# One-time beginning of a fused kernel: identity loaded first, tokens turned into three PSUM banks, buffer filling reordered between ScalarE and VectorE

### Which function is being tuned?

```python
def layernorm(x, w, b):
    mu = jnp.mean(x, axis=-1, keepdims=True)
    var = jnp.var(x, axis=-1, keepdims=True)
    return (x - mu) * jax.lax.rsqrt(var + EPS) * w + b
...
h = layernorm(x, n1_w, n1_b)
win, pad_hw = window_partition(h, WS)            # 16x16 padded to 28x28, four windows
qkv = win.reshape(bw, N, DIM) @ qkv_w + qkv_b
...
attn = jnp.einsum('bqc,bkc->bqk', q * scale, k)  # + rel_h + rel_w, softmax
out = jnp.einsum('bqk,bkc->bqc', attn, v)
...
t = t + _L1_attn_ref(_ln_t(t), ...)
t = t + _L1_ffn_ref(_ln_t(t), ...)
```

### Which lines change?

The identity is loaded right after the tokens, with a semaphore of its own. TensorE waits for it and for the normalized tokens, and turns all of them without waiting for an eviction: banks 7, 6 and 5. ScalarE evicts these banks ahead of the two buffer fillings, and fills `kae` before `ka`. The 12 operations on the padding of `kae` move from ScalarE to VectorE, behind its work on the value buffer. There VectorE clears only the blocks that stay zero, 3 of 7, in place of the whole buffer.

```diff
@@ sync
             sp.dma_start(xedge, xe[0]).then_inc(ld_x, 16)
+            sp.dma_start(ident[:], c_ident).then_inc(ld_i, 16)
...
-            for dst, src in ((ident[:], c_ident), (bcol[:], bias_cols), (brow[:], bias_rows), (kc, c_keys),
+            for dst, src in ((bcol[:], bias_cols), (brow[:], bias_rows), (kc, c_keys),
                              (kec, c_border), (pt[:, 0, 0, 0:P], c_mask)):
                 sp.dma_start(dst, src).then_inc(ld_c, 16)
@@ vector
             front_split(0, NT + 1)
-            V.memset(room[:, 0:(NT + 3) * HP * VB], 0.0).then_inc(setup_dve, 1)
-
-            dve.wait_ge(setup_dve, 2)
-            for v_ in (ve, vee):
-                V.memset(v_.rearrange("p t a (b c) -> p (t a) b c", c=HD)[:, :, 2:7:4, :], 1.0)
+            blocks = room[:, 0:(NT + 3) * HP * VB].rearrange("p (a b c) -> p a b c", b=7, c=HD)
+            V.memset(blocks[:, :, 1:6:2, :], 0.0)
+            V.memset(blocks[:, :, 2:7:4, :], 1.0)
...
             V.tensor_copy(maskb[:], pt[:, 0, 0, 0:P])
+
+            dve.wait_ge(setup_dve, 1)
+            dve.wait_ge(setup_act, 1)
+            for a in range(HP):
+                for r in (0, 1):
+                    src = slice(32 * (2 * (a // G) + r), 32 * (2 * (a // G) + r) + HD)
+                    V.tensor_scalar(kae[64 * r:64 * r + HD, a, :, EREAL:EKEYS],
+                                    kec[src, EREAL:EKEYS].unsqueeze(1).broadcast_to([HD, 2, EPAD]),
+                                    bcol[src, G + a % G:G + 1 + a % G], None, ALU.add)
+            dve.wait_ge(ld_i, 16)
             V.tensor_copy(identb[:], ident[:]).then_inc(setup_dve, 1)
@@ scalar
-            act.wait_ge(ld_c, 16 * 6)
+            act.wait_ge(ld_c, 16 * 5)
+            for k in range(2):
+
+                act.wait_ge(ln_tr, k + 1)
+                A.activation(xt[:, k, 0:N], ps[:, 7 - k, :], ACT.Identity, scale=bcol[:, N1 + k:N1 + k + 1],
+                             bias=bcol[:, N1 + 2 + k:N1 + 3 + k]).then_inc(ln_xt, 1)
+
+            act.wait_ge(ln_tr_e, 1)
+            for k in range(2):
+                last = A.activation(xt[:, k, N:N + P], ps[:, 5, k * P:k * P + P], ACT.Identity,
+                                    scale=bcol[:, N1 + k:N1 + k + 1], bias=bcol[:, N1 + 2 + k:N1 + 3 + k])
+            last.then_inc(ln_xt_e, 1)
+            A.copy(kae.rearrange("p a i t -> p (a i) t"), kec.unsqueeze(1).broadcast_to([P, 2 * HP, EKEYS]))\
+                .then_inc(setup_act, 1)
             A.copy(ka.rearrange("p a i t -> p (a i) t"), kc.unsqueeze(1).broadcast_to([P, 2 * HP, T]))\
                 .then_inc(setup_act, 1)
-            front_turned(0, NT + 1, N1)
-            A.copy(kae.rearrange("p a i t -> p (a i) t"), kec.unsqueeze(1).broadcast_to([P, 2 * HP, EKEYS]))\
-                .then_inc(setup_act, 1)
...
-            act.wait_ge(setup_dve, 1)
-            for a in range(HP):
-                for r in (0, 1):
-                    src = slice(32 * (2 * (a // G) + r), 32 * (2 * (a // G) + r) + HD)
-                    last = A.activation(kae[64 * r:64 * r + HD, a, :, EREAL:EKEYS],
-                                        kec[src, EREAL:EKEYS].unsqueeze(1).broadcast_to([HD, 2, EPAD]), ACT.Identity,
-                                        bias=bcol[src, G + a % G:G + 1 + a % G])
-            last.then_inc(setup_act, 1)
@@ tensor
-            pe.wait_ge(ld_c, 16 * 6)
-            front_turn(0, NT + 1)
+            pe.wait_ge(ld_i, 16)
+            pe.wait_ge(ln_xn, 1)
+            for k in range(2):
+                for j in range(NT):
+                    last = tr(ps[:, 7 - k, j * P:j * P + P], xn[:, j, k * P:k * P + P], ident[:])
+                last.then_inc(ln_tr, 1)
+            for k in range(2):
+                last = tr(ps[:, 5, k * P:k * P + P], xn[:, NT, k * P:k * P + P], ident[:])
+            last.then_inc(ln_tr_e, 1)
...
             pe.wait_ge(setup_pool, 3)
-            pe.wait_ge(setup_dve, 3)
-            pe.wait_ge(setup_act, 3)
+            pe.wait_ge(setup_dve, 2)
+            pe.wait_ge(setup_act, 2)
             pe.wait_ge(ld_r, 32)
```

More of the change, by code:

```diff
@@ L168, in build @@
         ot0, ot1 = area[:, AREA - 2 * N:AREA - N], area[:, AREA - N:AREA]
-        ld_x, ld_w, ld_c, ld_l2, ld_w2, ld_p, ld_e, ld_q, ld_r = (
-            sem(n) for n in ("ld_x", "ld_w", "ld_c", "ld_l2", "ld_w2", "ld_p", "ld_e", "ld_q", "ld_r"))
+        ld_x, ld_w, ld_c, ld_l2, ld_w2, ld_p, ld_e, ld_q, ld_r, ld_i = (
+            sem(n) for n in ("ld_x", "ld_w", "ld_c", "ld_l2", "ld_w2", "ld_p", "ld_e", "ld_q", "ld_r", "ld_i"))
         setup_dve, setup_pool, setup_act, dve_own, pool_own = (
@@ L530, in _ @@
             front_norm(0, 0, NT + 1)
-            dve.wait_ge(ld_c, 16 * 6)
+            dve.wait_ge(ld_c, 16 * 5)
             V.tensor_scalar(bcol[:, G:2 * G], bcol[:, G:2 * G], HD ** -0.5, None, ALU.mult)
@@ L581, in body_a @@
             def body_a(it, nxt):
+                dve.wait_ge(setup_act, 2)
                 dve.wait_ge(a_k, it * G + 1)
@@ L679, in _ @@
             V.memset(cv.rearrange("p a b c -> p (a b c)"), 1.0).then_inc(setup_dve, 1)
-            dve.wait_ge(setup_dve, 4)
+            dve.wait_ge(setup_dve, 3)
             def front_low(f, used):
@@ L1100, in _ @@
             start_counts(pe, "pe")
-            def front_turn(f, tiles):
-                for k in range(3 if tiles > NT else 2):
-                    front_turn_part(f, k)
             def front_turn_part(f, k, *free):
```

### Where does the old version spend its time?

The page is one execution under the profiler, slowest core; times in us unless marked ns, Lnnn a source line. Parts: engine busy times, 40 slices in busy tenths (PEclk is TensorE's granted clock), DMA queues, the critical chain, the costliest instruction groups (busy, mean ns, idle before and its releaser), DMA issues.

```text
span 884.9 us, 14666 instructions
## 1 busy us (share of the span) xinstructions
PE 822.8 (93%) x5272; PEld 664.9 (75%) x5272; DVE 455.8 (52%) x1005; ACT 469.1 (53%) x961; POOL 185.7 (21%) x257
## 2 busy tenths in 40 slices
PE   1989989979979899998998999999999999999998
PEld 0866766766676578887887678985999679986988
DVE  4888688697787824446663640056102740155001
ACT  5977578568568633336553734445233733455232
POOL 3050041023010022226500450026000450025000
PEclk9999999999999979999998999999999999999999
DMA  7010000000000010001100300000000000000000
GB/s 209 1 29 14 1 19 21 0 11 24 0 1 1 2 39 12 12 13 37 50 1 1 126 1 1 1 18 0 0 0 0 18 0 0 0 18 1 1 1 19
DMA packets 12710, 15.48 MB, mean 17 GB/s; under 512 B 5312, under 2 KB 10560, under 8 KB 12544
## 3 DMA queue, kind: packets, MB, share of 16 engines
q1 hardware_dynamic: 10656, 9.46, 3.5%
q0 software_dynamic: 2016, 5.51, 2.2%
HBM read 13.39 MB, written 1.57 MB: 17 GB/s over the span
## 4 chain that ended last, share of the span: by engine, by line
PE 76%; DVE 10%; ACT 7%; issue 4%; DMA 1%; SPq 1%; POOL 0%; DVEq 0%; ACTq 0%; POOLq 0%
PE ps L222 19%; PE ps L1599 14%; PE ps L1514 6%; PE ps L1241 5%; PE ps L1614 5%; PE ps L1159 4%; PE ps L1333 4%; PE ps L1139 3%; DVE area L284 2%; ACT area L1061 2%; ACT area L946 2%; PE ps L1147 2%; PE ps L1119 1%; PE ps L1539 1%; PE ps L1199 1%
## 5 line engine op out<-in xcount | busy, mean ns | idle before, releaser
L1599 PE MATMUL ps<-area 128*128 128x192 f32 x768 | 127.4, 326 | 0.0
L222 PE MATMUL ps<-xs,ws 128*128 128x512 f32 x460 | 122.1, 416 | 5.7 <-DVE xs L511 3.7
L1599 PEld LDWEIGHTS ps<-area 128*128 128x128 f32 x768 | 124.8, 190 | 2.1 <-issue 0.5
L222 PE MATMUL ps<-ws,wx 128*128 128x512 f32 x480 | 116.1, 397 | 1.3 <-DVE ws L827 1.3
L1087 ACT ACTIVATE area<-ps,bcol 128x512 f32<-128x512 f32 x96 | 65.7, 688 | 86.7 <-PE ps L222 86.7
L838 DVE TENSOR_TENSOR area<-ps,area 128x384 f32<-128x384 f32 x32 | 17.9, 558 | 177.9 <-PE ps L1599 177.8
L222 PEld LDWEIGHTS ps<-xs,ws 128*128 128x128 f32 x460 | 88.0, 197 | 26.0 <-issue 6.6
L222 PEld LDWEIGHTS ps<-ws,wx 128*128 128x128 f32 x480 | 89.2, 188 | 22.7 <-DVE ws L827 3.0
L946 ACT ACTIVATE area<-ps,nm 112x196 f32<-112x196 f32 (+1 forms) x240 | 85.6, 441 | 19.8 <-DVE nm L646 19.8
L423 POOL TENSOR_TENSOR area<-area,dstat 128x512 f32<-128x512 f32 x32 | 38.0, 1197 | 251.5 <-DVE dstat L781 251.5
L646 DVE TENSOR_REDUCE nm<-ps 112x4 f32<-112x784 f32 (+1 forms) x72 | 62.6, 873 | 26.3 <-PE ps L1139 21.3
(11 more groups left out here) (177 smaller groups left out, 1353.4 us busy)
## 6 DMA issues: line engine op xcount, KB each, us to landing
stage<-in_wall POOLq DMA_DIRECT2D x42, 128.0 KB, 2.4
area<-in_w2e SPq DMA_DIRECT2D x1, 2304.0 KB, 8.3
out<-xres SPq DMA_DIRECT2D x4, 384.0 KB, 2.6
xres<-in_x SPq DMA_DIRECT2D x1, 1152.0 KB, 6.8
area<-in_wall SPq DMA_DIRECT2D x2, 512.0 KB, 6.3
area<-in_w2a SPq DMA_DIRECT2D x1, 576.0 KB, 3.8
room<-in_rel SPq DMA_DIRECT2D x4, 128.0 KB, 5.6
xres<-in_x SPq DMA_DIRECT2D x1, 384.0 KB, 3.1
```

The costliest lines, as they stand in the source:

```text
L222: last = mm(out_, l, r, start=n == 0, stop=n == len(pairs) - 1)
L1599: last = mm(ps[:, 4 + b, s * D:s * D + D], hTd[:, m, b * T + s * P:b * T + s * P + P], w2x[:, e * MC + m, :], start=m == 0, stop=m == MC - 1)
```

### How fast was the old version?

| what | before |
|---|---|
| measured time, median of 3 runs | 886.29 us (885.42 to 890.17) |
| the profiled execution's own time | 886.6 us |
| span of the profiled execution | 884.9 us, granted clock 0.988 |
| TensorE matmul busy over the span | 822.8 us (93%) |
| ScalarE, VectorE busy over the span | 469.1 us (53%), 455.8 us (52%) |
| VectorE ends normalizing the tokens | at 10.92 us |
| first turning, 4 matmuls | 11.89 to 13.00 us, after waiting for the last of the six constant loads |
| second and third turning, 4 and 2 matmuls | at 15.35 and 17.34 us |
| VectorE evicts the first keys (L587) | 29.02 to 32.05 us, 4 operations of 16x512, 746 ns each |
| ScalarE evicts queries (L913), then keys (L919) | from 29.05 us, from 30.78 to 36.29 us |
| VectorE's first maxima of scores (L646) | at 45.26 us |

### What was predicted before the run?

The prediction took the prologue as a chain of single steps, not a full TensorE: split some 4.0 us earlier, about 4.0 us kept through the first maxima and the rest, giving 882.3 us, range 880.6 to 884.9.

### Faster or slower?

About level: a run takes 0.49% less time than it did.

| | before | after |
|---|---|---|
| measured time, median of 20 runs each | 886.78 us (885.25 to 890.95) | 882.32 us (880.08 to 886.42) |
| ratio, 95% interval | | 0.9951 (0.9939 to 0.9963) |
| own time of the profiled execution | 886.6 us | 886.42 us |
| its span, its mean granted clock | 884.9 us, 0.988 | 884.7 us, 0.978 |

A forecast was written before the change was run, and what follows sets the result against it.

The forecast's parts named there:

- The turning chain: Prologue, normalized tokens to split: three banks, ScalarE evicting from about 12.1 to 14.9 us, split at about 15.0, 4.0 earlier.
- The loads land in time: Prologue: relative-position and residual loads expected in time, so queries and keys run from about 17.6 us instead of 21.7.
- Queries and keys take 9.39 us again: TensorE behind the split: 9.39 us of continuous work, from about 17.6 to 27.0 us instead of 21.7 to 31.1.
- VectorE's bill: VectorE's prologue list: memsets about 1.7 and 1.2 us, 12 padding operations together about 5 us, free at about 26.8.
- Second position step: TensorE behind VectorE's key evictions, which end at 29.8 us instead of 32.05: step at 29.9 instead of 33.6.
- The paddings might cost 0.75 us each on VectorE: Strongest counter-case: paddings cost about 0.75 us or more each, key eviction ends where it did, time 887 us; no separate chance.
- The rest keeps the gain: Kernel behind the prologue: waits for this start and should keep about 4.0 us, giving 882.3 us.

The follow-up runs named there:

- identity last: Changed kernel with the identity loaded among the constants again and TensorE waiting for all six loads; 882.60 us, ratio 0.9950 to before.

### Why was the prediction right?

The main cause of the 4.5 us is the shorter chain from normalized tokens to split tokens, the high and low parts that TensorE computes queries and keys from: the split starts at 14.47 instead of 18.97 us. With the old turning put back alone (one PSUM bank for all three turns, a filling ahead of the first eviction) nothing was left: VectorE's first maxima of scores, the moment at which the prologue's lead enters the first attention units, came at 45.71 us, against 40.99 in the changed kernel and 45.26 before, and the kernel took 888.63 us, against 882.32 and 886.78. The shorter lists of ScalarE and VectorE keep the gain: with the 12 operations on the paddings put back on ScalarE alone the first maxima came at 45.09 us, with the whole value buffer cleared alone at 45.74. But about 2 us of each of these two delays go with a fall of TensorE's clock (below). Without that fall about 2.3 and 1.3 of the 4.3 us of lead would be left. So the lists alone give nothing, and the chain alone gives a part.

- **The turning chain, 4.0 us earlier.** Right, 0.5 us too small: split at 14.47, not 15.0. I had the three evictions last from 12.1 to 14.9 us; they ran back to back from 12.11 to 14.37.
- **The loads land in time.** Right: queries waited for VectorE's split (3.93 us, up to 17.21).
- **Queries and keys take 9.39 us again.** Wrong in size: 8.53 us here. It cost nothing, since they ended at 25.74 and the first position step (queries times relative positions) waited 1.59 us more, for the end of VectorE's list at 26.79.
- **VectorE's bill: memsets 1.7 and 1.2 us, paddings about 5, free at 26.8.** Each row came out as said (1.74, 1.18 and 5.09 us), and VectorE was free at 26.79. But two misses cancel there: the split came 0.5 us sooner than forecast, and the list behind it lasted 0.5 us longer. What the sum lacked, for the most part, is the idle time that the profile shows ahead of the memsets, 0.48 and 0.23 us. It belongs to their cost: with the whole value buffer cleared, 2,688 elements more, the memset's row was 2.24 us longer, but from the end of the split VectorE needed 2.8 us more for it, 1.04 ns for each element. The Trainium skill, VectorE: DVE Perf Modes, section "Zero memsets can be issued as uint32 (trn2)", has a memset cost one cycle per element; that the time goes by the elements is what these two traces show.
- **Second position step at 29.9, scores at 39.8, first maxima at 41.2.** 29.88, 39.23 and 40.99. That the first of these agrees rests on the same two misses.
- **The paddings might cost 0.75 us each on VectorE, and the time be 887 us.** They did not: they started about 0.42 us apart. A VectorE that was late did cost the gain: with the whole buffer cleared it reached the keys 2.95 us later, and the kernel took 888.55 us. Not all of that is VectorE's delay; part goes with the clock.
- **The rest keeps the gain of about 4.0 us, 882.3 us in all.** Right in the median (4.5 us, ratio 0.9951, interval 0.9939 to 0.9963), silent on what decides a single execution. That the time agrees to 0.02 us is luck: the gain was 0.5 us larger than forecast, and so was the time of the kernel before, 886.78 us over 20 runs against 886.29 over the three that the forecast started from. With the granted clock, runs of one kernel spread over 6 us: 880.08 us at a mean of 0.990, 886.42 at 0.978. The profiled execution started 4.27 us ahead and ended level.

The step that the prediction did not have at all is this clock. With the paddings on ScalarE and with the whole buffer cleared, TensorE idled for 2.36 and 3.45 us ahead of the position steps, the granted clock fell to 0.5, and the first maxima were later by another 2.16 and 1.81 us beyond the later start of those steps (4.10 less 1.94, and 4.75 less 2.94). With the whole buffer cleared and TensorE kept busy in the gap by ten matmuls of no use, the clock stayed at 1.00 and 1.69 us of it came back at that point. The changed kernel's own gap there is 1.59 us, and its clock did not fall. These are single executions, one of each kernel. So part of what the short lists protect is this step of about 2 us. But the total of the kernel that was kept busy did not improve (888.67 against 888.55 us), so that the saved fall shortens the kernel is not shown.

How much of each total is the clock's can be estimated. Over 130 executions of all kernels, a mean granted clock lower by 0.001 went with 0.51 us more (differences from each kernel's own mean, correlation -0.95). Brought to one mean clock at this rate, the mean times line up with the leads at the first maxima once the part that goes with the early fall is left out:

| kernel | lead at first maxima, us | the same without the early fall (estimate) | mean time below before at one mean clock, us (estimate) |
|---|---|---|---|
| changed | 4.27 | 4.27 | 4.2 |
| identity last | 3.18 | 3.18 | 3.6 |
| evictions behind the filling of `ka` | 2.52 | 2.52 | 2.1 |
| paddings on ScalarE | 0.17 | 2.33 | 2.5 |
| whole buffer cleared | -0.48 | 1.33 | 1.2 |
| the same, TensorE kept busy | 1.21 | 1.21 | 1.3 |
| old turning | -0.45 | -0.45 | -0.5 |

Runs with equal clocks say the same without the rate: at 0.986, the kernel before took 886.50 to 887.67 us (6 runs), with the whole buffer cleared 885.36 and 885.59, with the paddings on ScalarE 884.01 to 885.16 (3), and the changed kernel 882.37 to 883.15 (4). An early fall lowers a run's mean clock itself, so a comparison at equal clock leaves it out too. By this estimate a microsecond of lead is about a microsecond of the kernel, and the rest of the differences between the totals goes with the clock. Each lead is that of one execution, and the rate is fitted to the same runs; "before" are the 50 of the 130 executions that belong to it.

Left open: why the clock falls more often in some kernels. Those with late engines had lower means (0.9842 with the paddings on ScalarE, 0.9812 and 0.9807 with the whole clearing, 0.9871 and 0.9862 for before). An early fall of over 6 us to 0.5 is about 0.004 of the mean, 2 us at that rate; the 0.0059 between the whole clearing and before are more, 3.0 us, and the kernel that was kept busy has a mean as low without that fall. Its other falls were not isolated.

### What carries over to other kernels?

In a prologue of short steps, price each engine's whole list up to the first instruction that needs it, and move work only to an engine that is still ready in time: here the shorter lists were worth nothing without the chain shortened by 4.5 us, and the chain only 1 to 3 us, at equal clock, with either list long again. Price an instruction together with the idle time that the profile shows ahead of it when no wait explains that time. Put one-time filling behind whatever another engine waits for, and give independent steps PSUM banks of their own. Judge a gain of some microseconds by many executions and by times inside the trace, and compare executions at the same granted clock; one profiled execution here showed a gain of 0.2 us where the median showed 4.5.

### What did the runs show of the hardware?

- An idle TensorE of 2.36 us (paddings on ScalarE) and of 3.45 us (whole clearing) was followed by a granted clock of 0.50 for over 6 us; 1.59, 1.24 and 0.93 us at the same place were not. But a gap of 2.70 us behind the first scores was followed within 2 us by 0.50 in the profiled executions of the changed kernel (44 to 47 us), of the kernel with one filling put back ahead of the evictions and of both with the whole value buffer cleared, and by 1.00 for over 10 us in those with the identity last and with the paddings on ScalarE. So the length of a gap does not settle it. The Trainium skill, TensorE: Matmul & The Clock Gate, section "What's actually happening", describes an activity monitor that runs freely beside the kernel and halves the clock after idleness, so that the moment differs from run to run; the two outcomes of equal gaps agree with it.
- The profile's row of a memset on VectorE is shorter than its cost. 128x4704 and 128x2016 elements have rows of 3.98 and 1.74 us, 0.83 ns for each element of difference; from the end of the instruction before to the end of the memset they took 5.0 and 2.2 us, 1.04 ns, with no wait between.
- The 30 matmuls of the first queries and keys, the same code, took 8.53, 8.88, 9.16, 9.39, 9.52, 9.58, 9.84 and 9.87 us in the eight profiled executions, with a granted clock of 1.00 in the records throughout. The first ones are the slow ones: in the changed kernel 7 start from 17 to 20 us and 14 from 20 to 23; before, 8 from 23 to 26 and 13 from 26 to 29.
